# Narrow cross attention: the score products split into two halves of 64 rows, four heads and one bank each

## The edit

`kd` holds 4 instead of 8 heads in its free dimension: rows 0 to 63 hold the first four heads of a group of eight, rows 64 to 127 the other four. The mask `own` is the sum of the two halves of `heads`. Each 128-row product of 512 columns becomes two products of 64 rows and 256 columns, one from the lower and one from the upper rows; the lower rows' results go to the first bank of the tile, the upper rows' to the second. So heads lie in another order in the score tile, and the weighing maps its places back (`pair_at`). VectorE waits for both halves. The arrays that build `kd` are half as long.

```diff
-        kd = S.sb("kd", [P, BATCH, KC, HC, CTX])
+        kd = S.sb("kd", [P, BATCH, KC, RH, CTX])
...
+                    ch.step(G.tensor_tensor(own[:], heads[:, 0:RH], heads[:, RH:HC], ALU.add))
...
-                            V.tensor_tensor(kd[:, b, o], kT[:, o, None, b * CTX:(b + 1) * CTX].to_broadcast([P, HC, CTX]),
-                                            heads[:, :, None].to_broadcast([P, HC, CTX]), ALU.mult)
+                            V.tensor_tensor(kd[:, b, o], kT[:, o, None, b * CTX:(b + 1) * CTX].to_broadcast([P, RH, CTX]),
+                                            own[:, :, None].to_broadcast([P, RH, CTX]), ALU.mult)
...
+                def pair_at(place):
+                    r, k, half = place // 4, place // 2 % 2, place % 2
+                    return k * HC // 2 + r * RH // 2 + half
...
                     for k in range(KC):
-                        ins = nc.tensor.matmul(s_ps[:, t % 2, k * BANK:(k + 1) * BANK], qT[:, k, t * P:(t + 1) * P],
-                                               kd[:, t // QT, k].rearrange("p h k -> p (h k)"), start=True, stop=True)
-                    ins.then_inc(scores_ready, 1)
+                        for r in range(2):
+                            at, c0 = slice(r * RP, (r + 1) * RP), r * BANK + k * RH * CTX
+                            ins = nc.tensor.matmul(s_ps[:, t % 2, c0:c0 + RH * CTX], qT[at, k, t * P:(t + 1) * P],
+                                                   kd[at, t // QT, k].rearrange("p h k -> p (h k)"), start=True, stop=True)
+                            if k == KC - 1:
+                                ins.then_inc(scores_ready, 1)
...
-                    for j in range(HK // P):
-                        ins = nc.tensor.matmul(o_ps[:, j * 2 * V1:(j + 1) * 2 * V1], pT[:, t % 2, j * P:(j + 1) * P],
+                    for place in range(HK // P):
+                        j = pair_at(place)
+                        ins = nc.tensor.matmul(o_ps[:, j * 2 * V1:(j + 1) * 2 * V1], pT[:, t % 2, place * P:(place + 1) * P],
...
-                    dve.wait_ge(scores_ready, t + 1)
+                    dve.wait_ge(scores_ready, 2 * t + 2)
```

More of the change, by code:

```diff
@@ L1251, in narrow_cross_attention @@
     HC = P // D
+    RH = HC // 2
+    RP = P // 2
     NT = TILES
@@ L1287, in narrow_cross_attention @@
                 prepare(nc, name + "t", c, loads, jobs)
-        heads = S.sb("heads", [P, HC])
+        heads, own = S.sb("heads", [P, HC]), S.sb("own", [P, RH])
         ctxd = S.sb("ctxd", [P, 2, BATCH, 2, CTX])
         kT = S.sb("kT", [P, KC, CTOK])
-        kd = S.sb("kd", [P, BATCH, KC, HC, CTX])
+        kd = S.sb("kd", [P, BATCH, KC, RH, CTX])
         vd = S.sb("vd", [P, BATCH, HEADS, V1])
@@ L1367, in _ @@
                         V.tensor_scalar(kT[:, o, :], ps[:, 0:CTOK], D ** -0.5, None, ALU.mult).then_inc(k_copied, 1)
-                    dve.wait_ge(made, 4)
+                    dve.wait_ge(made, 5)
                     dve.wait_ge(k_copied, KC)
```

## What the kernel has to compute

```
q   = (x @ Wq + bq)                       # 4 x 512 x 256, 16 heads of 16
k,v = context @ Wk + bk, context @ Wv + bv  # 4 x 64 x 256
att = softmax(q_h . k_h / sqrt(16))       # per head, over 64 context rows
out = (att_h . v_h, heads side by side) @ Wo + bo
```

## The kernel as it stood

| | us |
|---|---|
| median of three runs | 2646.68 |
| profiled execution, first to last instruction | 2645.8 |
| TensorE matmul busy, whole span | 2120.5 (80%) |
| VectorE busy, whole span | 1712.4 (65%) |
| stretch 1045 to 1117 (`l1x`, steady tiles): PE / VectorE / ScalarE busy of 72.00 | 72.00 / 49.23 / 33.32 |
| stretch 2486 to 2560 (`l3x`, steady tiles): PE / VectorE / ScalarE busy of 74.00 | 72.07 / 57.33 / 33.62 |
| granted TensorE clock in these two stretches | 0.98 and 1.00 of full speed |

### Profiler output for the unedited kernel

One profiled execution on the slowest core, in us unless ns is written; L12 is line 12 of the kernel. 1 busy time (PEld: TensorE's weight loads), 2 busy tenths in 40 slices (PEclk: granted clock), 3 DMA queues, 4 the chain that ended last, 5 costly groups with the idle time before them and its releaser, 6 DMA issues. The chain is left out here.

```text
span 2645.8 us, 28181 instructions
## 1 busy us (share of the span) xinstructions
PE 2120.5 (80%) x10151; PEld 1320.6 (50%) x10181; DVE 1712.4 (65%) x2551; ACT 1191.6 (45%) x1889; POOL 588.6 (22%) x344
## 2 busy tenths in 40 slices
PE   5789889695699987969875888888798989283895
PEld 3456557584323334857631444444465654161574
DVE  5555355433677745731187999999865766858665
ACT  2334422110266663411046899999932236312340
POOL 2321122120242103012100666564201210000100
PEclk8889999697899998969987999999889989696996
DMA  6553120343655500034310000000021000000001
GB/s 124 90 85 45 61 96 1 108 159 110 111 72 64 64 1 22 1 109 157 125 44 32 1 1 1 1 1 1 34 91 36 1 0 0 0 8 21 0 1 38
DMA packets 107525, 126.69 MB, mean 48 GB/s; under 512 B 14823, under 2 KB 98676, under 8 KB 106357
## 3 DMA queue, kind: packets, MB, share of 16 engines
q1 hardware_dynamic: 99094, 112.27, 18.5%
q0 software_dynamic: 2880, 7.48, 0.8%
q10 hardware_dynamic: 5408, 5.07, 0.6%
HBM read 91.11 MB, written 33.29 MB: 47 GB/s over the span
## 5 line engine op out<-in xcount | busy, mean ns | idle before, releaser
L3340 DVE TENSOR_TENSOR_SCAN l2s_h<-l2w_aw 128x2048 f32<-128x2048 f32 x64 | 290.1, 4533 | 5.3 <-ACT l2s_rs L3463 5.3
L3268 PE MATMUL l2s_big<-g_xn,g_ident 128*128 128x512 f32 x512 | 258.4, 607 | 11.6 <-ACT g_xn L3456 6.4
L3427 POOL TENSOR_SCALAR l2w_aw<-l2w_aw 128x2048 f32<-128x2048 f32 x64 | 212.5, 3320 | 141.5 <-DVE l2w_aw L3332 136.3
L591 DVE TENSOR_REDUCE l1at_nm<-l1at_s 128x1 f32<-128x512 f32 x256 | 162.2, 685 | 64.8 <-PE l1at_s L441 64.0
L3260 PE MATMUL l2s_c_ps<-g_ident,l2s_h 128*128 128x128 f32 x1024 | 148.9, 279 | 55.7 <-ACT g_xn L3456 36.2
L3260 PEld LDWEIGHTS l2s_c_ps<-g_ident,l2s_h 128*128 128x128 f32 x1024 | 117.2, 141 | 146.6 <-issue 87.5
L691 ACT ACTIVATE g_xn<-l1at_s 128x512 f32<-128x512 f32 x256 | 143.6, 598 | 82.8 <-PE l1at_s L465 82.2
L3456 ACT ACTIVATE g_xn<-l2s_c_ps,l2s_ct 128x512 f32<-128x512 f32 x256 | 163.3, 691 | 16.0 <-PE l2s_c_ps L3260 15.8
L591 DVE TENSOR_REDUCE l0at_nm<-l0at_s 128x2 f32<-128x384 f32 x128 | 69.7, 557 | 92.4 <-PE l0at_s L441 91.4
L3449 ACT ACTIVATE l2w_aw<-l2s_dt,l2w_A 128x2048 f32<-128x2048 f32 x64 | 128.4, 2008 | 0.0
L3268 PEld LDWEIGHTS l2s_big<-g_xn,g_ident 128*128 128x128 f32 x512 | 81.9, 190 | 82.0 <-ACT g_xn L3456 59.4
(11 more groups left out here) (867 smaller groups left out, 4863.8 us busy)
## 6 DMA issues: line engine op xcount, KB each, us to landing
l1f_w<-in_L_ffn_w_dram SPq DMA_DIRECT2D x16, 1024.0 KB, 6.9
l0f_w<-L_ffn_experts_inter_dram SPq DMA_DIRECT2D x7, 1024.0 KB, 5.3
l0f_w<-n_L_ffn_experts_out_dram SPq DMA_DIRECT2D x7, 1024.0 KB, 10.1
l0at_qs<-l0at_parts SPq DMA_DIRECT2D x18, 256.0 KB, 9.2
l0at_ks<-l0at_parts SPq DMA_DIRECT2D x18, 256.0 KB, 17.5
l1at_qs<-l1at_parts SPq DMA_DIRECT2D x18, 256.0 KB, 9.3
l1at_ks<-l1at_parts SPq DMA_DIRECT2D x18, 256.0 KB, 20.9
expert_rows<-g_zeros SPq DMA_DIRECT2D x1, 4096.0 KB, 12.8
```

The lines of the kernel that those rows point to most:

```text
L591: V.tensor_reduce(nm[:, s % 2, qts[0]:qts[-1] + 1, r], s1[:, u % 3, 0:len(qts) * KEYS].rearrange("p (q k) -> p q k", k=KEYS), AX, ALU.max, ...
L3268: nc.tensor.matmul(acc[:, tb, :], ident[:], hCT[:, tb, :], start=n == 0, stop=n == NST - 1).then_inc(acc_done, 1)
L3340: V.tensor_tensor_scan(out=h_all[:, i % 2].rearrange("p c t -> p (c t)"), data0=dA[:, i % 2].rearrange("p c t -> p (c t)"), data1=wd[:, i ...
L3427: nc.gpsimd.tensor_scalar(wd[:, i % 3], wd[:, i % 3], 10.0, -10.0, ALU.min, ALU.max).then_inc(clipped, 1)
```

## Timing with the edit

New time over old: 0.9929, so faster.

With the change the kernel took 2630.01 us (median of 4 runs, 2627.73 to 2631.82) beside 2647.16 us before (4 runs): ratio 0.9929, 95% interval 0.9909 to 0.9949, a gain of 17 us.

What follows compares the result with a forecast made beforehand. The prediction took TensorE to bound both narrow cross attentions in their steady part; 0.70 to 0.81 us per tile times 32 tiles gave 22 to 26 us, less 2 for layer 3, and it predicted 2624 us, range 2617 to 2633.

Steps and rivals of the forecast that it cites:

- TensorE sets the pace in both layers: Both narrow cross attentions, steady part: TensorE has no gap in its 5.47 us step, while VectorE waits 0.96 us per tile.
- Two halves run side by side, as the products of that form in an earlier stage do: Score products: eight 64-row records overlap like 63 earlier records at 0.114 us each, taking 0.91 us instead of 1.72.
- A tile gains 0.70 to 0.81 us: Score products per tile: 1.72 us becomes 0.91 to 1.02, including up to 0.11 us for unpartnered first and last records.
- Times 32 tiles: Whole kernel: the gain per tile of 0.70 to 0.81 us counts 32 times, giving 22 to 26 us.
- VectorE's chain in layer 3 takes 2 us of it: Layer 3: the way from scores through maximum and exponential to the turn becomes tight, so 2 us come off the gain.
- The shorter build of the key array brings nothing: Key array build: it lies under the query products, so shortening it gains nothing.
- The other side, that short groups do not overlap: Score products: each record drains first, eight take 3.0 us, 1.28 more per tile, about 2688 us; chance of slower 0.03.

## Afterwards

### Why the prediction was right, and where a term was off

The kernel became 17 us faster (2647.16 to 2630.01 us) because the score products of a tile, four 128-row records of 512 columns one after the other, became eight 64-row records of 256 columns of which two run at a time, one in each half of TensorE's rows: the records' own time went from 1.72 to 0.86 us per tile, and after a price of 0.35 us for going to 64 rows and back the step from tile to tile went from 5.46 to 4.96 us in both layers. The mechanism of the forecast was right. Its sum was not: a gain of 22 to 26 us less 2 would have given 2623 to 2627 us, and the measured 2630.01 us lies within the stated 2617 to 2633 because that range was drawn wider than the sum, not because the sum came out; that is in part luck.

- *TensorE sets the pace in both layers.* Right. Before and after, VectorE waits for the scores in each tile (0.96 us in layer 1 before, 0.34 after; 1.09 and 0.59 in layer 3), and what TensorE saved, 0.50 us, shows in the step. After the change TensorE is shown busy for 63.00 of 63.00 us of layer 3 (2481 to 2544).
- *Two halves run side by side, as the products of that form in an earlier stage do.* Right, and shown by putting all products on the same 64 rows: same products, columns, banks and switches, and at full clock the group took 1.92 us in place of 1.07, the step 5.82 us in place of 4.96. With each pair made twice, 16 records in both halves took 1.93 us. Cutting the 128-row products to 256 columns, without halves, left the time at 2646.52 us, so shorter products alone give none.
- *A tile gains 0.70 to 0.81 us.* This term was mis-sized; a tile gained 0.50 us. The forecast charged at most 0.11 us for the ends of a short group, on the idea that the first and the last record have no partner. They have: after the change the eight records of a tile start in four pairs, each pair's two within 0.01 us. What costs is the change between 128-row and 64-row products, 0.35 us per tile for the way in and the way out, and it is paid without any pairing too: with all products on the same 64 rows the columns took the same 1.72 us as before the change, and the step at full clock was still 0.36 us longer (5.82 beside 5.46). At each change the trace shows weights that are no longer loaded ahead: before, they came 0.21 us before the product, now in the same instant. Doubling the pairs added 0.86 us and not 1.21, so the price is per group. Two more switches per tile, by putting the turn of the output between the pairs, added 0.37 us per step in layer 1, while the same cut between 128-row products added nothing there (5.46 us). A part of the price could be read before the change: where the stream of 64-row products from which the overlap was taken ended, the next 128-row product started 0.31 us after the last record, whose 256 columns take 0.215 us. The Trainium skill, TensorEngine Tiling (Array Packing), Key Properties, says that tiles run in parallel and that a change of the tiling mode, not of the tile alone, drains TensorE. The trace agrees with the first (pairs that start together), and with the second in that only the change of rows costs, 0.35 us for two changes here; that TensorE drains is not seen in a row of its own.
- *Times 32 tiles.* Right: 32 times the measured 0.503 us is 16.1 us, and from the first score product to the last maximum the two layers gained 7.84 and 8.05 us, 15.9 us together. The forecast of 22 to 26 us less 2 was too high by the gain per tile, not by the count.
- *VectorE's chain in layer 3 takes 2 us of it.* Not so: the step is 4.96 us in both layers. VectorE still waited 0.59 us per tile; whether the chain would have held at the 4.6 us that the columns alone would give was not tried. When the turn of the output was moved ahead of half of the scores, it waited for VectorE's quotient and layer 3 slowed to 5.64 us per tile.
- *The shorter build of the key array brings nothing.* The trace does not speak against it: each build operation fell from 0.68 to 0.41 us, but in layer 1 the first score product comes 1.03 us behind the end of the query products in both kernels. It was not tried alone.
- *The other side, that short groups do not overlap.* It did not happen; even with both lower products placed ahead of both upper ones the step stayed at 4.97 us (2629.23 us).

What stays open: how the 0.35 us divide between waiting for the product before to end and the weight load that follows. By the starts of the records some 0.20 us lie on the way in (0.095 ahead of the first pair, 0.105 between it and the second) and 0.155 us on the way out (0.10 ahead of the turn, 0.055 between its two records); the rows do not part it further.

### What to carry to other kernels

Where the contracted data are block-diagonal or need only 64 rows, two products on opposite halves of the rows, each into its own bank as here (one bank for both was not tried), halved TensorE's time on the columns; the saving counts only if TensorE sets the pace, so look for a consumer that waits for those products. Charge each group of such products one way in and one way out (0.35 us together here), so keep them in one long group and put no full-height product between them. An estimate from the pace of an unbroken stream of such products (63 in a row in this kernel) leaves that price out; look also at how the stream is entered and left.

### What the runs showed of the hardware

- Going from 128-row to 64-row products cost some 0.20 us and the way back 0.155 us per group of score products, and the step bore the 0.35 us whether both halves were at work or only one (5.82 beside 5.46 us with one half, for the same columns).
- The partner of a product need not stand next to it in the program: with two lower-half products ahead of two upper-half ones the step stayed at 4.97 us, and the eight records still started in four pairs, some 0.014 us apart within a pair.
- With all score products on the lower 64 rows, TensorE's granted clock stayed at 0.50 (1.2 GHz, the lower level) from 1045 to 1100 us, although TensorE is shown busy for 55.00 of these 55.00 us, and it was full later in the same loop. The step was 11.15 us at the lower level and 5.82 us at the upper one. With both halves in use and each pair made twice, the clock was 0.90 from 1045 to 1060 us and 1.00 from 1060 to 1100. All five executions with the lower half alone had a mean clock of 0.882 to 0.889, the kernel before beside them 0.898 to 0.903. Why the clock stayed low was not tried.
